# Blocks of 16, 8 and 8 token tiles in a fused vision tower with routed experts

### Which function is being tuned?

```python
x = unfold_patches(inputs)                      # 4096 tokens of 256 values
g = noisy_linear_1(x); x = g * tanh(softplus(g)) * noisy_linear_2(x)
h = x @ W3.T + b3 + position_code               # 128 values per token
# attention over 64 sequences of 64 tokens, 8 heads of 16; keys are the queries
q, v = split(layernorm(h) @ W_qkv)
score = -(q2[:, None] + q2[None, :] - 2 * q @ q.T)
scale = 1 / (norm_of_q_over_the_sequence * max_norm_of_x + 1e-10)
h = h + softmax(100 * score * scale) @ v @ W_proj + b_proj
# 32 experts, the best two for each token
x = layernorm(h); w = top2(sigmoid(x @ expert_sel.T))
out = h + sum over the two experts e of w[e] * (relu(x @ keys[e]) @ values[e])
```

### Which lines change?

Blocks are 4, 2 and 2 groups in place of 3, 3 and 2. SyncE reads the rows of up to four chunks from the table at once, VectorE the experts of two. ScalarE computes both squares of a group ahead of the first copy of values, and VectorE sums them in two halves. The key copies of chunks 6 to 9 stand one place earlier, and the maximum norms of the last 12 tiles after the second half of group 3's heads.

```diff
-    GB = (3, 3, 2)
+    GB = (4, 2, 2)
...
+                if c % 4 == 0:
+                    many = min(4, SCH[b] - c)
+                    _, rows = nc.values_load_multi_w_load_instructions(
+                        etab[0:1, b, 1, c * GT:(c + many) * GT], engines=[mybir.EngineType.SP], ...
+                    for i in range(many):
+                        row_at[n + i] = rows[GT * i:GT * i + GT]
...
                 if nxt:
                     e_sq(g + 1, 0)
+                    e_sq(g + 1, 1)
                     e_v(g + 1, 0)
-                    e_sq(g + 1, 1)
...
-                dve.wait_ge(S["q_squared"], 2 * g + 2)
...
-                dve.tensor_reduce(v8[:, u], sq[:, :].rearrange("p (x d) -> p x d", d=HD), AX_X, ALU.add)\
-                   .then_inc(S["q_norms"], 1)
+                for q in range(2):
+                    dve.wait_ge(S["q_squared"], 2 * g + q + 1)
+                    dve.tensor_reduce(v8[:, u, 16 * q:16 * q + 16],
+                                      sq[:, 256 * q:256 * q + 256].rearrange("p (x d) -> p x d", d=HD), AX_X, ALU.add)\
+                       .then_inc(S["q_norms"], 1)
...
+                if c % 2 == 0:
+                    many = min(2, SCH[b] - c)
+                    _, both = nc.values_load_multi_w_load_instructions(
+                        etab[0:1, b, 0, c * GT:(c + many) * GT], engines=[mybir.EngineType.DVE], ...
...
                 d_o(g, 0)
-                if g == 3:
-                    seq_norms(2)
                 if nxt:
                     d_cc(g + 1)
                 d_o(g, 1)
+                if g == 3:
+                    seq_norms(2)
...
+            key_copy(6)
             d_top(G)
-            key_copy(6)
+            key_copy(7)
             d_route(G - 1)
-            key_copy(7)
+            key_copy(8)
             if G - 2 in LAST:
                 d_etab(LAST.index(G - 2))
             d_route(G)
-            key_copy(8)
+            key_copy(9)
             d_units(BLOCKS - 1)
-            key_copy(9)
             key_copy(10)
```

More of the change, by code:

```diff
@@ L263, in _ @@
                       .then_inc(S["zero_done"], 16)
+            row_at = {}
             def load_chunk(n):
@@ L270, in load_chunk @@
                     sp.wait_ge(S[f"scat{b}"], 2 * BT[b] * 16)
-                _, at = nc.values_load_multi_w_load_instructions(
-                    etab[0:1, b, 1, c * GT:c * GT + GT], engines=[mybir.EngineType.SP], min_val=1, max_val=E * SU[b] * P,
-                    skip_runtime_bounds_check_because="d_units takes the last row of a region at most, and the first is P or later")
+                if c % 4 == 0:
+                    many = min(4, SCH[b] - c)
+                    _, rows = nc.values_load_multi_w_load_instructions(
+                        etab[0:1, b, 1, c * GT:(c + many) * GT], engines=[mybir.EngineType.SP], min_val=1, max_val=E * SU[b] * P,
+                        skip_runtime_bounds_check_because="d_units takes the last row of a region at most, and the first is P or later")
+                    for i in range(many):
+                        row_at[n + i] = rows[GT * i:GT * i + GT]
                 if n >= XR:
                     sp.wait_ge(S["rowsT_in_psum"], n - XR + 1)
-                for t, row in enumerate(at):
+                for t, row in enumerate(row_at.pop(n)):
                     sp.dma_start(xg[:, n % XR, t, :], xg_dram[b][bass.ds(row, P), :]).then_inc(S[f"xg_l{n % XR}"], 16)
@@ L451, in e_sq @@
                 if g >= 1:
-                    act.wait_ge(S["q_norms"], g)
+                    act.wait_ge(S["q_norms"], 2 * g)
                 act.wait_ge(S["qv_in_psum"], GT * g + 2 * q + 2)
@@ L801, in d_v @@
                 u = g % 2
-                dve.wait_ge(S["q_squared"], 2 * g + 2)
                 if g >= 2:
                     dve.wait_ge(S["seq_norm_ps"], g - 1)
-                dve.tensor_reduce(v8[:, u], sq[:, :].rearrange("p (x d) -> p x d", d=HD), AX_X, ALU.add)\
-                   .then_inc(S["q_norms"], 1)
-                dve.wait_ge(S["q_norms"], g + 1)
+                for q in range(2):
[3 more added lines that the diff above has]
+                       .then_inc(S["q_norms"], 1)
+                dve.wait_ge(S["q_norms"], 2 * (g + 1))
                 if g >= 2:
@@ L999, in d_pos_y @@
                                              op0=ALU.add, op1=ALU.subtract).then_inc(S["pos_y_done"], 1)
+            expert_at = {}
             def key_copy(n):
@@ L1009, in key_copy @@
                     dve.wait_ge(S["hidden_ps"], n - KR + 1)
[L1010 to L1013, removed]
+                if c % 2 == 0:
+                    many = min(2, SCH[b] - c)
+                    _, both = nc.values_load_multi_w_load_instructions(
+                        etab[0:1, b, 0, c * GT:(c + many) * GT], engines=[mybir.EngineType.DVE], min_val=0, max_val=E - 1,
+                        skip_runtime_bounds_check_because="1 to E of the E experts begin at or before a unit, and d_etab takes one off")
+                    for i in range(many):
+                        expert_at[n + i] = both[GT * i:GT * i + GT]
+                for t, e in enumerate(expert_at.pop(n)):
                     dve.tensor_copy(keyc[:, n % KR, t:t + 1, :], keys_sb[:, bass.ds(e, 1), :]).then_inc(S["keys_copied"], 1)
@@ L1213, in t_a2 @@
             def t_a2(g):
-                pe.wait_ge(S["q_norms"], g + 1)
+                pe.wait_ge(S["q_norms"], 2 * (g + 1))
                 pe.wait_ge(S["xT_copied"], g + 1)
```

### Where does the old version spend its time?

One profiled execution on the slowest core, in us unless ns is written; L12 is line 12 of the kernel. 1 busy time (PEld: TensorE's weight loads), 2 busy tenths in 40 slices (PEclk: granted clock), 3 DMA queues, 4 the chain that ended last, 5 costly groups with the idle time before them and its releaser, 6 DMA issues.

```text
span 291.9 us, 9397 instructions
## 1 busy us (share of the span) xinstructions
PE 243.5 (83%) x3205; PEld 206.9 (71%) x3205; DVE 193.1 (66%) x833; ACT 179.5 (61%) x379; POOL 151.7 (52%) x165
## 2 busy tenths in 40 slices
PE   7999997999999799989999979989999699840000
PEld 3455566988888788877899969989998699730000
DVE  3658988488888989988987788861555353622220
ACT  2289989778779596865656747767776557530000
POOL 6603440020307575757477527735777477766760
PEclk9999999999999999999999999999999979995555
DMA  5999998000001110103345768988999999782230
GB/s 165 325 397 406 325 297 239 4 3 2 2 4 41 39 47 29 51 29 101 103 148 175 215 179 248 264 234 235 254 287 252 256 246 267 204 215 73 81 89 9
DMA packets 69789, 47.75 MB, mean 164 GB/s; under 512 B 6384, under 2 KB 65392, under 8 KB 69488
## 3 DMA queue, kind: packets, MB, share of 16 engines
q1 hardware_dynamic: 44528, 28.28, 31.9%
q10 hardware_dynamic: 21120, 10.49, 12.3%
q0 software_dynamic: 4096, 8.40, 9.9%
HBM read 24.07 MB, written 23.07 MB: 161 GB/s over the span
## 4 chain that ended last, share of the span: by engine, by line
PE 49%; DVE 11%; ACT 9%; issue 9%; POOL 8%; DMA 8%; SPq 1%; POOLq 0%; DVEq 0%; ACTq 0%
PE bank L1155 9%; POOL arena_a L369 8%; PE bank L1473 7%; PE bank L1492 7%; PE bank L1273 4%; PE bank L1461 4%; DMA arena_a<-xg_rows 3%; DMA arena_a<-y_rows,pos_y 3%; PE bank L1304 3%; PE bank L1245 3%; ACT xn L429 2%; PE bank L1173 2%; PE bank L1168 2%; PE bank L1287 2%; DVE b_tok L840 2%
## 5 line engine op out<-in xcount | busy, mean ns | idle before, releaser
L363 POOL DMA_INDIRECT xg_rows<-xn,pos_u x64 | 62.9, 983 | 48.6 <-DVE pos_u L957 30.9
L369 POOL DMA_INDIRECT arena_a<-y_rows,pos_y x64 | 60.9, 952 | 29.6 <-issue 18.7
L1473 PE MATMUL bank<-arena_a,arena_b 128*128 128x128 f32 x320 | 43.5, 279 | 4.3 <-ACT arena_a L606 3.7
L1492 PE MATMUL bank<-values_sb,arena_b 128*128 x320 | 43.7, 280 | 0.9 <-ACT yb L620 0.9
L1473 PEld LDWEIGHTS bank<-arena_a,arena_b 128*128 128x128 f32 x320 | 39.4, 194 | 6.0 <-ACT arena_a L606 4.3
L1492 PEld LDWEIGHTS bank<-values_sb,arena_b 128*128 128x128 f32 x320 | 39.7, 195 | 1.5 <-issue 1.1
L1097 DVE SCALAR_TENSOR_TENSOR h<-arena_a,topw,h 128x128 f32<-128x128 f32 x32 | 11.4, 355 | 44.0 <-DMA arena_a<-y_rows,pos_y 43.9
L1014 DVE COPY arena_b<-keys_sb 128x128 f32 x160 | 27.2, 238 | 15.3 <-issue 9.9
L613 ACT ACTIVATE arena_b<-bank 128x512 f32<-128x512 f32 x40 | 23.9, 598 | 17.3 <-PE bank L1473 16.0
L329 POOL TENSOR_TENSOR rstd<-veps,mhalf 128x4 f32<-128x4 f32 x8 | 8.3, 1036 | 48.6 <-DVE veps L765 48.6
L620 ACT ACTIVATE yb<-bank 128x512 f32<-128x512 f32 x40 | 23.9, 597 | 14.5 <-PE bank L1492 13.9
(11 more groups left out here) (160 smaller groups left out, 462.0 us busy)
## 6 DMA issues: line engine op xcount, KB each, us to landing
arena_a<-xg_rows SPq DMA_DIRECT2D x160, 64.0 KB
y_rows<-yb ACTq DMA_DIRECT2D x40, 256.0 KB
xg_rows<-zeros SPq DMA_DIRECT2D x24, 256.0 KB, 3.9
arena_a<-patches_t SPq DMA_DIRECT2D x8, 512.0 KB, 9.4
keys_sb<-keys_t SPq DMA_DIRECT2D x1, 2048.0 KB, 12.9
values_sb<-values_t SPq DMA_DIRECT2D x1, 2048.0 KB, 17.2
tokens_out<-arena_a SPq DMA_DIRECT2D x7, 256.0 KB, 3.3
xg_rows<-xn,pos_u POOLq DMA_INDIRECT x64, 2.2
```

The lines of the kernel that those rows point to most:

```text
L363: pool.indirect_dma_start(xg_dram[b], bass.IndirectOffsetOnAxis(ap=pos_u[:, k, t:t + 1], axis=0), xn[:, t, :], None).then_inc(S[f"scat{b}" ...
L369: pool.indirect_dma_start(yg[:, t % YR, k, :], None, y_dram[block_of(t)], bass.IndirectOffsetOnAxis(ap=pos_y[:, k, t:t + 1], axis=0))\
L1473: mm = pe.matmul(banks[HID_BANK][:, P * t:P * t + P], keyc[:, n % KR, t], xgT[:, n % 2, P * t:P * t + P], start=True, stop=True)
L1492: mm = pe.matmul(banks[Y_BANK][:, P * t:P * t + P], hexT[:, n % 2, P * t:P * t + P], values_sb[:, bass.ds(e, 1), :].rearrange("p a d -> p ...
```

### How fast was the old version?

| | |
|---|---|
| time, median of 3 | 291.82 us |
| the profiled execution's own time | 293.78 us |
| its span | 291.9 us |
| PE / DVE / ACT / POOL busy | 243.5 / 193.1 / 179.5 / 151.7 us |
| mean granted TensorE clock | 0.944 of full speed |
| chain that ended last: PE / DVE / ACT / POOL / DMA | 49% / 11% / 9% / 8% / 8% of the span |

### What was expected?

The end was taken to be set by a chain through GpSimd's gathers, VectorE's sums and SyncE's stores. Gathers +1.5 to +4.4, first rows +2.5, gains -3.5 gave about +2 us: 293.8 us, range 289.5 to 297.0.

### Did it help?

The edit cost 1.5% of the run time.

The changed kernel takes 296.34 us (median of four executions, 295.97 to 297.15) against 291.75 us (290.95 to 292.12) beside it: a ratio of 1.0148, 95% interval 1.0095 to 1.0201. It is slower, by 4.6 us.

What follows compares the result with a forecast made beforehand.

Steps and rivals of the forecast that it cites:

- The wait for the first rows: Start of the expert chunks: block 0's table comes later, so TensorE waits about 2.5 us for its first row loads.
- Later gathers: GpSimd's gathers at the end: block 0's wait for two chunks more, costing a net 1.5 to 4.4 us.
- the first term: TensorE's wait of about 2.5 us for block 0's first rows, at the start of the expert chunks.
- Squares ahead of values: Attention groups: VectorE waits less for the second square, saving 0.3 to 0.5 us a group, about 2 us.
- VectorE's 1.69 us wait for the table's product: Attention: VectorE's wait for the product behind block 0's table moves from group 5 to group 6; no gain counted.
- Fewer table reads and earlier key copies: Table reads and VectorE's key copies for the chunks: together a gain of perhaps 1.5 us.
- The way to the other side: Faster case, chance 0.32: all 5.5 us of waiting for squares leaves attention and the table wait hides, giving 289.5 us.
- the table wait: TensorE's wait of about 2.5 us at the chunks' start, as block 0's table is written later.

### Why was the prediction right in direction and short in size?

The main cause of the measured 296.34 us against 291.75 is the first block of 16 tiles. With only the blocks put back to 12, 12 and 8, the kernel took 0.9835 of the time of before; with only the blocks changed, 1.0254. Through the blocks, the main path is the late start of the expert chunks: holding the first row loads back, with the old blocks and gathers as early as those allow, gave 1.0159 by itself, as much as the whole change (1.0148). That hold came out longer than the one that the new blocks make (the second chunk began 6.75 us later than with only the blocks put back, and 5.0 us later in the changed kernel); so it shows that a late start suffices, not its exact share.

Point by point, with chunks counted from 0:

- **The wait for the first rows, put at 2.5 us.** This is the term that was mis-sized. Its parts, 1.2 us from the table to the first load and an estimated 2 to 3 us for issue and landing, less 2 us by which the product stands ahead, add up to 1.2 to 2.2 us and not to 2.5. The mechanism was right: block 0's table now comes out of a product that stands just ahead of the first transposes, and TensorE stood still for 3.85 us. From the table's write at 140.70 to the first load at 142.62 it took 1.92 us, with 1.21 us for the read of 16 rows, then 1.63 us until the last of the chunk's four loads was issued, and 2.40 us until that had landed (start, duration):

  ```profile
  141.21 1.21 SPq L275
  ...
  144.25 2.40 DMA arena_a<-xg_rows
  ```

  But above all the forecast counted the wait alone. After it, the clock was granted at 0.50 of full speed for 8 us of busy work, so the stretch from the first transposes to the keys of chunk 1 took 9.57 us, and 6.01 us without the wait: 3.56 us more. Together that is 7.4 us in place of 2.5. That a wait can be followed by a slow clock could be read in the trace of before: behind its one wait for rows, 2.51 us late in the chunks (first line, from the timeline), the clock was granted at 0.68 in the stretch from 236 to 240 us, with TensorE busy throughout (second line; the 0.68 is the third number from its end):

  ```profile
  233.75 0.66 PE L1461 MATMUL bank<-ident,arena_a 128*128 128x128 f32 x4 [2.51 <-DMA arena_a<-xg_rows]
  ...
  236.00:240.00 4.00, 4.00 (x26) 4.00 (x26) 1.95 (x8) 1.79 (x3) 3.09 (x4) 0.68 0.98 257
  ```
- **Later gathers, put at 1.5 to 4.4 us.** Delaying only the first gather by two chunks moved the last gather by 2.9 us and the ratio from 0.9835 (only the blocks put back) to 0.9977, so the size was fair. Adding it to the first term was not: both delay the same chain of sums, output stores and row loads. In the changed kernel chunk 1 was 5.0 us behind the kernel with only the blocks put back, and the last chunk 5.07 us; at the end the later gathers added nothing on top. They seem to show where the start gets better: with work put into the wait, chunk 1 came 2.55 us earlier and the last gather only 1.08 us. That the gathers hold back the rest is argued, not shown.
- **Squares ahead of values, put at 2 us.** With the old blocks, the last scores of attention came 2.74 us earlier than before (141.83 against 144.57), and VectorE's wait for squares fell from 5.5 to 1.7 us, with these blocks as in the changed kernel. How that divides among squares, halves and the moved norms was not tried. The forecast missed that the blocks add as much: with them alone the scores came 2.98 us earlier, nearly all of it in the last two groups. The forecast had VectorE's 1.69 us wait for the table's product move one group later and counted nothing for it; there it stands behind what the last group's scores need. That this is the whole gain was not tried. All in all attention ended 5.6 us earlier, and the wait and the half clock took more than that.
- **Fewer table reads and earlier key copies, put at 1.5 us.** One read per chunk again made no difference (1.0147). The earlier copy did take away a wait of 1.63 us that TensorE had before the keys of chunk 6, but three chunks later a new one stands, 1.46 us, for the last block's unit table from VectorE. From the keys of chunk 1 to those of chunk 13 the kernel before took 34.52 us and the changed one 33.90, so some 0.6 us is left of the 1.5.
- **The way to the other side, 289.5 us if attention gains all and the table wait hides.** Something like it happens with the old blocks: 3.8 of the 5.5 us come off, the wait for the first rows is gone, and the time is 0.9835 of before. The blocks decided which side it was.

That the time fell inside the range of 289.5 to 297.0 us is in part luck, as errors of opposite sign met: the late start cost 4.9 us more than was counted for it, the later gathers added nothing at the end where 1.5 to 4.4 us were counted, and the blocks gave attention nearly 3 us for which nothing was counted.

That the late start cost so much more than its wait is shown by four kernels with it: from the first transposes to the keys of chunk 1 they took 9.57 us (the changed kernel), 9.61 (the new blocks alone), 8.95 (rows read one chunk at a time) and 8.67 (row loads held back), against 6.01 with only the blocks put back and 6.06 before. That start and gathers overlap at the end follows from the runs that moved one of them; what a full removal of the late start, with the block of 16 tiles kept, would leave was not tried.

### What carries over to other kernels?

When work is regrouped, look for the one product at the end of the first group on which the next stage's first load hangs, and count how far ahead of its use it stood: here it went from 16 us of slack to none. A stall of TensorE between two dense stages can cost its own length and then the slow clock behind it, as 3.85 us of wait here cost 7.4, so cost the stretch up to full clock, not the wait; and look for such a stretch in the trace of the kernel before. And two delays that feed one chain need not add; each has to be tried alone.

### What did the runs show of the hardware?

TensorE did 0.31 us of work between 143 and 147 us; the granted clock was 0.71 in that stretch, 0.50 and 0.51 (1.2 of 2.4 GHz) in the next two, with 4.00 of 4.00 us busy, and 1.00 from 155 to 159. The same 64 products took 3.63 us there and 2.08 us at full clock. Two shorter waits, 1.10 and 1.48 us with work between, still brought 0.78 and 0.79 over stretches of 4 us, where single waits of 1.39 and 1.62 us late in the changed kernel, at 209 and 223 us, left the clock at 1.00. The Trainium skill, page "TensorE: Matmul & The Clock Gate", part 1, states these two rates, 1.2 and 2.4 GHz, and that the clock goes by how busy the engine has been; the traces here agree, with 0.50 after the still stand and 1.00 elsewhere in attention and at the start of the chunks.

Reading 16 values from the table into SyncE's registers took 0.98 to 2.15 us, median 1.56, in the changed kernel; reading four took 0.30 us, median, in the kernel before and in the one that reads one chunk's rows at a time. For the same values the long read is not shorter than four short ones (1.56 against 1.2 us).
